# Last batch of a gated layer norm in two pairs of tiles: own tanh, variance, power, coefficients and brackets for each

### Which function is being tuned?

```python
# x: (8, 512, 256) float32, 8 batches of 512 tokens
mask = (cond_1024 < 0.8)                      # (8, 256), one entry per batch and channel, one channel forced
x = x + mask[:, None, :] * x                  # a gain of 1 or 2 per batch and channel
attn = (cond_1024 @ Wv.T + bv) @ Wo.T + bo    # one row per batch
h = gelu(concat([x, attn]) @ Wg1.T + bg1)     # exact gelu, per token 256 channels
g = sigmoid(h @ Wg2.T + bg2)                  # one gate per token
fused = g * attn + (1 - g) * x
mean, var = fused.mean(-1), fused.var(-1)
out = x + (fused - mean) * rsqrt(var + 1e-5) * gamma + beta
```

### Which lines change?

Only the last batch (and the bracket of the batch ahead of it) is handled otherwise.

- Its four tiles are two pairs, and each pair has its own tanh, variance, power, coefficients, turn, split and bracket. The first pair's run in the middle of the last gate step. GpSimd shifts tanh by -1 and +1 for the first pair, ScalarE for the second.
- Tiles 0 and 1 share a PSUM bank, tiles 2 and 3 get a bank each, so each of these has its own bracket matmul of 256 columns.
- The matmul that adds scaled x serves tiles 1 (scaled by ScalarE) and 3 (scaled by GpSimd); VectorE combines tiles 0 and 2 and ScalarE copies tiles 3 and 1 out one after the other.
- On TensorE the turn-back of tiles 0 and 1 comes ahead of the third gate tile, and the bracket of the batch before ahead of the turn-back of tiles 2 and 3. The fill matmuls behind the power are 12 instead of 20 and follow the first turn of coefficients.
- The last stores are three: tile 0, tile 2, and tiles 1 and 3 together.

```diff
-WARM_UP, FILL_V, FILL_A, WARM_UP_SQUARES, WARM_UP_POWER = 24, 3, 4, 14, 20
+WARM_UP, FILL_V, FILL_A, WARM_UP_SQUARES, WARM_UP_POWER = 24, 3, 4, 14, 12
...
         def e_pair(b, u, j):
 
-            return (spare, e_bank[2])[j] if b == BATCH - 1 else e_bank[2 * u + j]
+            return e_bank[2 * u + j]
+
+        def e_tile(b, u, i):
+
+            if b == BATCH - 1:
+                return spare[:, i * D:(i + 1) * D] if i < 2 else e_bank[i][:, 0:D]
+            return e_pair(b, u, i // 2)[:, (i % 2) * D:(i % 2 + 1) * D]
...
                 if s >= BATCH:
 
                     b = s - 2
-                    for pair in (first_pair, last_pair) if b < LAST else (first_pair,):
-                        sp.wait_ge(out_ready, b * TILES + pair.stop)
-                        sp.dma_start(out_v[b, :, pair], xg[:, b, pair]).then_inc(stored, 16)
+                    if b < LAST:
+                        for pair in (first_pair, last_pair):
+                            sp.wait_ge(out_ready, b * TILES + pair.stop)
+                            sp.dma_start(out_v[b, :, pair], xg[:, b, pair]).then_inc(stored, 16)
+                    else:
+                        for n in range(PAIR):
+                            sp.wait_ge(out_ready, LAST * TILES + n + 1)
+                            sp.dma_start(out_v[LAST, :, 2 * n], xg[:, LAST, 2 * n]).then_inc(stored, 16)
...
+            def last_batch(u):
+
+                t, base = th[:, u, first_pair], LAST * POOL_STEPS
+                pool.wait_ge(tanh_done, LAST + 1)
+                pool.wait_ge(lhs_ready, LAST)
+                pool.wait_ge(pt_ready, LAST)
+                pool.tensor_scalar(tm[:, first_pair], t, -1.0, None, ALU.add).then_inc(pool_step, 1)
+                pool.tensor_scalar(tp[:, first_pair], t, 1.0, None, ALU.add).then_inc(pool_step, 1)
+                pool.wait_ge(pool_step, base + 2)
+                for n, pair in enumerate((first_pair, last_pair)):
+                    if n:
+                        pool.wait_ge(shifted_ready, 2)
+                    pool.tensor_tensor(tq[:, 1, pair], tm[:, pair], stat[:, u, pair, mean_at(LAST)], ALU.mult).then_inc(pool_step, 1)
+                    pool.wait_ge(ve_ready, LAST + n + 1)
+                    pool.tensor_tensor(rs[:, pair], ve[:, u, pair], minus_half[:, pair], ALU.pow).then_inc(pool_step, 1)
+                    pool.wait_ge(pool_step, base + POOL_STEPS + 2 * n)
+                    if n:
+                        pool.wait_ge(lhs_psum, LAST + 1)
+                    pool.tensor_tensor(lhs_written(LAST)[:, :, pair], parts_of(tq[:, :, pair]),
+                                       rs[:, pair].unsqueeze(1).unsqueeze(3).to_broadcast([P, 2, PAIR, PARTS]), ALU.mult).then_inc(lhs_ready, 1)
+                    if n == 0:
+                        pool.wait_ge(out_ready, (LAST - SLOTS + 1) * TILES)
+                    pool.tensor_tensor(pt[:, u, pair], tm[:, pair], rs[:, pair], ALU.mult).then_inc(pt_ready, 1)
+                pool.wait_ge(pt_ready, BATCH + 1)
+                pool.tensor_tensor(xp[:, 1], xg[:, LAST, 3], pt[:, u, 3:4].to_broadcast([P, D]), ALU.mult).then_inc(xp3_ready, 1)
+
...
+                if s == LAST + 1:
+                    last_batch(o)
+                elif has(s, 1):
...
                 def square(i, b, u):
 
-                    act.wait_ge(e_ready, b * 2 + i // 2 + 1)
+                    act.wait_ge(e_ready, b * 2 + (i // 2 + 1 if b < LAST or i == 0 else i))
                     act.wait_ge(stat_ready, b * TILES + i + 1)
-                    nc.scalar.activation(junk_a[:, u, i], e_pair(b, u, i // 2)[:, (i % 2) * D:(i % 2 + 1) * D], ACT.Square,
+                    nc.scalar.activation(junk_a[:, u, i], e_tile(b, u, i), ACT.Square,
                                          bias=stat[:, u, i, mean_at(b):mean_at(b) + 1], scale=-1.0,
                                          accum_out=ss_x[:, u, i:i + 1]).then_inc(sq_done, 1)
...
+                def tanh_last(pair, w):
+
+                    act.wait_ge(z_done, LAST * TILES + pair.stop)
+                    nc.scalar.activation(th[:, w, pair], z[:, w, pair], ACT.Tanh, bias=half_bg2[:], scale=0.5).then_inc(tanh_done, 1)
...
                 elif s == LAST:
                     tile(1)
+                    square(0, s, u)
+                    tanh_last(first_pair, u)
                     tile(2)
-                    square(0, s, u)
+                    rows_high(s - 1)
                     square(1, s, u)
-                    rows_high(s - 1)
                     tile(3)
                 elif s == LAST + 1:
                     square(2, LAST, o)
-                    tanh()
+                    tanh_last(last_pair, o)
                     square(3, LAST, o)
-                else:
+                    act.wait_ge(tanh_done, BATCH + 1)
+                    act.wait_ge(lhs_ready, LAST)
+                    act.wait_ge(pt_ready, LAST)
+                    nc.scalar.activation(tm[:, last_pair], th[:, o, last_pair], ACT.Identity, bias=minus_one[:]).then_inc(shifted_ready, 1)
+                    nc.scalar.activation(tp[:, last_pair], th[:, o, last_pair], ACT.Identity, bias=ones[:, 0:1]).then_inc(shifted_ready, 1)
                     rows_high(LAST)
-                    scaled_last(PAIR + 1)
-
-            steps(act, step, BATCH + 2)
-
-            act.wait_ge(d_ready, BATCH * 2)
-            nc.scalar.activation(xg[:, LAST, last_pair].rearrange("p i d -> p (i d)"), e_pair(LAST, LAST_SLOT, 1)[:], ACT.Copy).then_inc(last_out_ready, 1)
-            act.wait_ge(last_out_ready, 1)
-            act.dma_start(out_v[LAST, :, last_pair], xg[:, LAST, last_pair]).then_inc(stored, 16)
+                    act.wait_ge(xg_ready, BATCH * XG_PIECES)
+                    act.wait_ge(pt_ready, BATCH)
...
+                    rows_high(LAST + 1)
+
+            steps(act, step, BATCH + 1)
+
+            act.wait_ge(d_ready, BATCH * 2 + 1)
+            act.wait_ge(xp3_ready, 1)
+            nc.scalar.activation(xg[:, LAST, 3], e_tile(LAST, LAST_SLOT, 3), ACT.Copy).then_inc(last_out_ready, 1)
...
+                def last_sums(n, w):
+
+                    pair = (first_pair, last_pair)[n]
+                    t, base = th[:, w, pair], (LAST + n) * DVE_STEPS
+                    dve.wait_ge(tanh_done, LAST + n + 1)
+                    nc.vector.scalar_tensor_tensor(cb[:, pair], t, 1.0, stat[:, w, pair, cov_at(LAST)], ALU.add, ALU.mult).then_inc(dve_step, 1)
+                    nc.vector.scalar_tensor_tensor(ca[:, pair], t, 1.0, ss_a[:, LAST:BATCH].to_broadcast([P, PAIR]), ALU.add, ALU.mult).then_inc(dve_step, 1)
+                    dve.wait_ge(dve_step, base + 2)
+                    nc.vector.scalar_tensor_tensor(gsa[:, pair], t, 1.0, ca[:, pair], ALU.add, ALU.mult).then_inc(dve_step, 1)
+
+                def last_squares(n, w):
+
+                    pair = (first_pair, last_pair)[n]
+                    t, base = th[:, w, pair], (LAST + n) * DVE_STEPS
+                    dve.wait_ge(sq_done, LAST * TILES + pair.stop)
+                    nc.vector.scalar_tensor_tensor(cc[:, pair], t, 1.0, ss_x[:, w, pair], ALU.subtract, ALU.mult).then_inc(dve_step, 1)
+                    dve.wait_ge(dve_step, base + 4)
+                    nc.vector.tensor_tensor(cd[:, pair], cc[:, pair], cb[:, pair], ALU.add).then_inc(dve_step, 1)
+                    dve.wait_ge(dve_step, base + 5)
+                    nc.vector.scalar_tensor_tensor(cv[:, pair], t, 1.0, cd[:, pair], ALU.subtract, ALU.mult).then_inc(dve_step, 1)
+
+                def last_variance(n, w):
+
+                    pair = (first_pair, last_pair)[n]
+                    dve.wait_ge(dve_step, (LAST + n + 1) * DVE_STEPS)
+                    nc.vector.scalar_tensor_tensor(ve[:, w, pair], cv[:, pair], 4.0 * D * LN_EPS, gsa[:, pair], ALU.add, ALU.add).then_inc(ve_ready, 1)
 
                 behind, done = has(s, 1), has(s, 2)
...
                     if s == LAST:
                         rows_split(s - 1)
+                        last_squares(0, u)
                 elif s == LAST + 1:
                     logit(3, LAST, o)
-                    variance()
+                    last_variance(0, o)
                     combine(0)
+                    last_sums(1, o)
+                    last_squares(1, o)
+                    last_variance(1, o)
                     combine(1)
+                    rows_split(LAST)
                     combine(2)
                     combine(3)
+                    rows_split(LAST + 1)
                 else:
-                    scaled_last(PAIR)
-                    rows_split(LAST)
                     combine(0)
-                    combine(1)
+                    combine(2)
 
             steps(dve, step, BATCH + 2)
...
                     if s == LAST:
                         pe.wait_ge(z_done, (LAST - 1) * TILES + PAIR + 1)
-                        pe.wait_ge(out_ready, (s - 2) * TILES + 2 * j)
+                        pe.wait_ge(out_ready, (s - 2) * TILES + 4 * j)
...
```

(132 more changed lines are left out.)

### Where does the old version spend its time?

One profiled execution on the slowest core, in us unless ns is written; L12 is line 12 of the kernel. 1 busy time (PEld: TensorE's weight loads), 2 busy tenths in 40 slices (PEclk: granted clock), 3 DMA queues, 4 the chain that ended last, 5 costly groups with the idle time before them and its releaser, 6 DMA issues.

```text
span 62.3 us, 1323 instructions
## 1 busy us (share of the span) xinstructions
PE 56.4 (91%) x355; PEld 49.1 (79%) x355; DVE 44.2 (71%) x197; ACT 41.9 (67%) x161; POOL 39.0 (63%) x79
## 2 busy tenths in 40 slices
PE   3998999999999999999999999999999999966800
PEld 3967898999899888988988998898899798654400
DVE  0045448796895799689779968977996895698500
ACT  0638640869899949949994994999499449903120
POOL 6920000078379979959976985997698699564000
PEclk9999999999999999999999999999999999999999
DMA  0899879969999995599299759928005302504444
GB/s 0 190 391 341 230 238 421 388 186 363 421 279 216 368 326 221 213 308 405 103 345 368 297 213 316 376 118 339 0 0 211 132 5 111 226 0 168 168 176 161
DMA packets 5071, 14.54 MB, mean 234 GB/s; under 512 B 692, under 2 KB 1224, under 8 KB 5064
## 3 DMA queue, kind: packets, MB, share of 16 engines
q1 hardware_dynamic: 4744, 14.16, 63.9%
q10 hardware_dynamic: 320, 0.30, 1.4%
HBM read 10.26 MB, written 4.20 MB: 232 GB/s over the span
## 4 chain that ended last, share of the span: by engine, by line
PE 82%; ACT 5%; DVE 5%; issue 3%; POOL 0%; DVEq 0%; POOLq 0%
PE bank L805 44%; PE bank L828 10%; PE bank L812 6%; PE bank L845 5%; PE bank L709 4%; ACT junk_a L439 3%; DVE xg L613 3%; PE bank L722 3%; PE bank L736 2%; PE bank L851 2%; PE bank L750 1%; ACT bank L433 1%; PE bank L744 1%; PE bank L838 1%; ACT xg L498 1%
## 5 line engine op out<-in xcount | busy, mean ns | idle before, releaser
L805 PE MATMUL bank<-wg_x,xT 128*128 128x260 f32 (+2 forms) x128 | 33.1, 383 | 0.0
L348 POOL TENSOR_TENSOR xg<-x_sb,xg_gain 128x1024 f32<-128x1024 f32 x8 | 19.0, 2378 | 9.3 <-DVE xg_gain L598 9.3
L805 PEld LDWEIGHTS bank<-wg_x,xT 128*128 128x128 f32 x128 | 22.4, 190 | 3.0 <-DVE z L584 0.3
L584 DVE CUSTOM_DVE_ANT_0 junk_v<-bank,wg_sb 128x256 f32<-128x256 f32 x32 | 13.4, 419 | 3.3 <-ACT bank L433 3.1
L439 ACT ACTIVATE junk_a<-bank,stat 128x256 f32<-128x256 f32 x32 | 14.9, 469 | 0.3 <-PE bank L828 0.3
L812 PE MATMUL bank<-bias_parts,lane_r 128*128 128x256 f32 x32 | 15.0, 469 | 0.0
L613 DVE SCALAR_TENSOR_TENSOR xg<-xg,pt,bank 128x256 f32<-128x256 f32 x30 | 12.9, 475 | 0.6 <-PE bank L845 0.6
L433 ACT ACTIVATE bank<-bank 128x256 f32<-128x256 f32 x32 | 12.2, 381 | 0.0
L432 ACT ACTIVATE stat<-bank 128x4 f32<-128x4 f32 (+4 forms) x32 | 5.5, 173 | 9.2 <-PE bank L812 9.2
L366 POOL TENSOR_TENSOR rs<-ve,minus_half 128x4 f32<-128x4 f32 x8 | 8.3, 1038 | 4.1 <-DVE ve L642 4.1
L828 PE MATMUL bank<-consts_sb,xT 128*128 128x128 f32 x64 | 9.6, 272 | 0.0
(11 more groups left out here) (90 smaller groups left out, 59.9 us busy)
## 6 DMA issues: line engine op xcount, KB each, us to landing
xt_sb<-in_xt SPq DMA_DIRECT2D x8, 512.0 KB, 5.2
x_sb<-in_x SPq DMA_DIRECT2D x8, 512.0 KB, 5.2
out<-xg SPq DMA_DIRECT2D x6, 512.0 KB, 2.8
out<-xg SPq DMA_DIRECT2D x3, 256.0 KB, 2.0
xg_gain<-late_gain_rows SPq DMA_DIRECT2D x1, 512.0 KB, 6.8
wv_sb<-in_wv SPq DMA_DIRECT2D x1, 256.0 KB, 3.0
wo_sb<-in_wo SPq DMA_DIRECT2D x1, 256.0 KB, 3.3
wg_a<-in_wga SPq DMA_DIRECT2D x1, 256.0 KB, 5.2
```

The costliest lines, as they stand in the source:

```text
L348: pool.tensor_tensor(xg[:, b, at], x_sb[:, x_slot(b), at], xg_gain[:, b:b + 1].to_broadcast([P, step_of, D]), ALU.mult).then_inc(xg_ready, 1)
L584: nc.vector.tensor_tensor_reduce(junk_v[:, i], h_bank[h_at(s * TILES + i)][:, W_AT:W_END], wg2_sb[:], 1.0, 0.0, ALU.mult, ALU.add, accum_o ...
L805: mm(h_bank[h_at(s * TILES + i)][:, cols], x1, w, start=(n == 0), stop=False)
```

### How fast was the old version?

| what | value |
|---|---|
| time, median of 3 runs | 64.4 us (63.87 to 64.47) |
| the profiled execution | 64.22 us, its span 62.3 us |
| TensorE busy | 56.4 us, 91% of the span |
| VectorE / ScalarE / GpSimd busy | 44.2 / 41.9 / 39.0 us (71 / 67 / 63%) |
| chain that ended last | PE 82%, ACT 5%, DVE 5%, issue 3% |
| granted TensorE clock | full in all 40 slices |

### What happened to the run time?

Run time went up by 2.1%.

| what | before | after |
|---|---|---|
| time, median | 64.44 us | 65.56 us |
| ratio to before | 1 | 1.0211, 95% interval 1.0156 to 1.0266 |
| profiled execution / its span | 64.22 / 62.3 us | 65.56 / 63.8 us |
| GpSimd's last multiply starts | 50.96 us | 51.17 us |
| last store issued (ScalarE's queue) | 59.58 us | 60.88 us |

A forecast was written before the change was run, and what follows sets the result against it. TensorE was taken to bound the kernel up to the last gate step, then a four-engine chain to the last store; later squares against cheaper power, brackets and copies won some 0.15 us, giving 64.2 us (63.4 to 64.9).

The forecast's parts named there:

- the end moved forward by some 0.15 us: Last copy on ScalarE: predicted to end at 59.4 us, where before it ended at 59.55, so some 0.15 us won.
- the step that put the last gelu at 53.2 us and the last square at 54.3: ScalarE, last gate step: last gelu at 53.2 us instead of 52.75, last square at 54.3 instead of 53.83.
- The delay of the gelu: ScalarE, last gate step: third gate tile some 0.5 us later and one tanh more, so last gelu at 53.2 us.
- some 0.5 us later as forecast: TensorE, last gate step: the third gate tile comes some 0.5 us later behind the moved turn-back of 0.60 us.
- The power does go by columns: GpSimd, last batch: if power goes by columns, two take about 0.6 us, against 1.04 us for four.
- the case that I named as the strongest for slower: GpSimd: two powers of 1.04 us in a row; end moves about 0.5 us, time 64.8 us; slower by over 1%: 0.23.
- the second split: Last batch, second pair: split waits for the first bracket and two combines, coming at 57.55 us instead of 57.31.
- the last bracket: TensorE, last batch: 0.67 us of matmuls start ahead of the split; two half-width brackets end near 58.6 us.
- the copies: ScalarE, end: two copies of 0.38 us each replace one of 0.60, from 58.65 to 59.4 us.

### Why was the prediction wrong?

The forecast was a small gain, 64.2 us, with the end moved forward by some 0.15 us. The kernel took 65.56 us against 64.44, a ratio of 1.0211 (1.0156 to 1.0266).

**The main cause: VectorE waits for GpSimd.** The change puts the first pair's sums on VectorE into the middle of the last gate step, where GpSimd multiplies the last batch of x by its gain, one instruction of 128x1024 that takes 2.36 us. The first of the sums, cb (128x2, both tensor operands in SBUF), took 1.73 us instead of the usual 0.16 and ended when that multiply ended. Everything that VectorE does next came that much later: the third logit at 53.73 us though its gelu was done at 52.01, the split for the batch before at 54.07, its bracket on TensorE after a wait of 1.83 us, the turn-back behind that bracket, and ScalarE's square after a wait of 2.10 us. From the start of that multiply to the issue of the last store the kernel before took 8.62 us, the changed one 9.71. With the sums moved behind the last logit, and all else of the change kept, cb took 0.18 us, the last store came at 8.62 us again, and the ratio to the kernel before fell from 1.0211 to 1.0101, so by the ratios about half of the loss was gone. In the kernel before, a pair of small instructions without use at that place, one of them held for 1.74 us, cost 0.9% (a ratio of 1.0091), and another such pair, with one held for 1.67 us, 0.6% (1.0056).

**What is held.** In the kernel before, an instruction with one operand in PSUM took 0.15 us beside GpSimd's multiply, and one of cb's form with both in SBUF, right behind it, 1.67 us. The combines and logits, which read PSUM, run beside that multiply in every batch at their own length (0.47 to 0.48 and 0.41 to 0.43 us). With the multiply cut into four, cb took 0.15 us, but the next two instructions 0.72 and 0.65 us, one piece each: the hold lasts as long as the GpSimd instruction that is under way. The Trainium skill, "SBUF — State Buffer", section "Who interferes with whom", says this as a rule: VectorE's second port pair to SBUF is GpSimd's only one, a VectorE instruction with two SBUF inputs contends with a GpSimd instruction that reads SBUF, and whoever starts first has the pair for the whole instruction. The traces agree: 1.73 and 1.67 us with two SBUF inputs, 0.15 us with one of them in PSUM.

A one-input instruction from SBUF to SBUF (128x2, float32), put at the same place of the kernel before, was held as well, for 1.74 us, which I had expected to run free. The Trainium skill, "VectorE: DVE Perf Modes", section "Mode 2×_2P — use both read ports for one tensor", describes how such an instruction takes both ports for its one tensor; the 1.74 us agree with that, though no run here shows which mode it ran in.

**The step that failed.** It is the step that put the last gelu at 53.2 us and the last square at 54.3, from the moved turn-back and one tanh more: it had no term for the first pair's sums on VectorE ahead of the third logit. The gelu came even earlier, at 52.74; the last square came at 55.88, because cb was held for 1.73 us and the turn-back stood behind it. Three sums of 0.16 us would have been a small omission; the sum lacked the wait. The old timeline had the answer in it: GpSimd's multiply from 50.96 to 53.33 us, and VectorE's last combine ahead of the third logit ending at 51.68, right inside. It had the hold itself, too. In the kernel before, the variance of one batch began beside such a multiply, just ahead of its end (18.86 + 2.37 = 21.23 us), and that is the longest cb of its eight, 0.22 us, done at 21.25; the other seven took 0.17 us or less, after their multiply:

```profile
18.86 2.37 POOL L348 TENSOR_TENSOR xg<-x_sb,xg_gain 128x1024 f32<-128x1024 f32 x1
...
21.03 0.22 DVE L631 SCALAR_TENSOR_TENSOR cb<-th,stat 128x4 f32<-128x4 f32 x1 [0.16 <-ACT th L446]
```

**What held, and what was mis-sized.** The delay of the gelu was put at the wrong tile. The moved turn-back changed places with the third gate tile, which starts at 50.35 instead of 49.82 us, some 0.5 us later as forecast; the fourth, to which the last gelu belongs, starts at 51.47 us in both kernels. The power does go by columns in good part: 0.71 us for two, 1.04 for four, where I took 0.6. The first pair's power was done (56.08 us) ahead of the second pair's variance (57.21), so the case that I named as the strongest for slower, two full powers one behind the other, did not come. The rest of the sum can be read from the run with the sums moved, in which cb was not held: the second split began at 57.72 us against my 57.55, the last bracket ended at 58.88 against 58.6, and the copies at 59.58 against 59.4. These small shortfalls, 0.2 to 0.3 us, eat the forecast gain; even without the hold the last store is not issued earlier than before.

**What stays open.** With the hold gone a loss of about 1% was left (1.0032 to 1.0169). The stores of 1 KB rows are one part at most: the last store's issue took 0.64 us instead of 0.38, and counted from the start of its issue it landed after 2.5 us instead of 2.3, but with the new stores alone in the kernel before the ratio was 1.0034 (0.9991 to 1.0078), which can't be told from nothing. TensorE's new order is not the main cause: with the turn-back ahead of the bracket the squares ran at 53.03 us, but tanh still waited for the late logit, and the kernel took 65.69 us, a ratio of 1.0245. In that run the last store was issued 9.29 us after the multiply's start instead of 9.71, so the order made the hold dearer by some 0.4 us; with cb free the same order cost nothing by this measure (8.62 us). The time did not follow those 0.4 us, because in its profile two of the last stores took longer (1.06 instead of 0.33 us to issue one, 3.0 instead of 2.5 us until the other had landed). The profile with the multiply in four pieces shows the same (1.17 and 3.0 us). Why is not settled. In both profiles a load of 16 KB of instructions runs on the DMA engines while the slow store is issued (from 59.9 to 60.8 us and from 59.7 to 60.9 us); in the changed kernel such a load ends at 60.4 us, ahead of these two stores, and with the sums moved, and in the kernel before, none runs behind 52 us. That is a candidate and no more, as no run here separates it.

### What carries over to other kernels?

Before a small VectorE instruction is moved to an earlier place, look at what GpSimd runs there: if the instruction has its operands in SBUF alone, it can cost as much as what is left of GpSimd's instruction, here some ten times its own length (1.73 against 0.16 us), and all later work of VectorE pays. An instruction that reads PSUM ran free at the same place. The hold stood in the profile as busy time and not as a wait: compare the longest duration of a form with its least, and look for a GpSimd instruction that ends at the same moment. To cut the GpSimd instruction into pieces shortened a hold, but each further instruction was held anew; to move the small ones past it took the hold away.

### What did the runs show of the hardware that was not expected?

The hold seems to work the other way round too; no run was made for it. In five batches of the kernel before, GpSimd's write of the coefficients (128x24) took 0.41 us while VectorE scaled a tile from SBUF to SBUF, and in the other three, where VectorE read PSUM beside it, 0.23 us. The timeline of the kernel before, near 45 us:

```profile
45.01 0.48 DVE L593 TENSOR_SCALAR xT<-xt_sb,gain 128x512 f32<-128x512 f32 x1
...
45.16 0.41 POOL L368 TENSOR_TENSOR lhs<-tq,rs 128x24 f32<-128x24 f32 x1
```

VectorE's instruction had begun first, and here it was GpSimd that took longer.
